# Scan pairs summed on VectorE, the instance norm in the block before, two biases as matmul rows, and new positions in the instruction order

**Profiler page.** How to read it: one execution, slowest core, us unless ns; L and a number is a source line. 1 busy time by engine, 2 the same in 40 slices (tenths; PEclk the granted TensorE clock), 3 DMA queues, 4 the chain that set the end, 5 groups by cost and what they waited for, 6 DMA issues and landing times. The chain is left out here.

```text
span 9555.7 us, 85286 instructions
## 1 busy us (share of the span) xinstructions
PE 7845.0 (82%) x30314; PEld 4979.6 (52%) x30314; DVE 6736.8 (70%) x9698; ACT 4709.8 (49%) x7615; POOL 1029.4 (11%) x1262
## 2 busy tenths in 40 slices
PE   5666888888879798797987788788887979877979
PEld 3232445654457445563456544565445744565458
DVE  6999668766787757876688766876678775783131
ACT  2444664456544475355753466445654457532421
POOL 1222001110111100110011100101101110010000
PEclk7888998999989899898998899998988989988989
DMA  2222112122121212212112211212112121121010
GB/s 73 72 67 74 49 51 63 50 59 53 50 68 48 71 39 54 65 47 66 51 52 64 61 52 51 64 45 61 53 50 68 49 70 43 49 66 33 21 37 16
DMA packets 195346, 518.87 MB, mean 54 GB/s; under 512 B 16078, under 2 KB 75098, under 8 KB 189114
## 3 DMA queue, kind: packets, MB, share of 16 engines
q1 hardware_dynamic: 194906, 513.20, 19.7%
HBM read 435.28 MB, written 77.86 MB: 54 GB/s over the span
## 5 line engine op out<-in xcount | busy, mean ns | idle before, releaser
L753 PE MATMUL psum<-scan_work,ident 128*128 128x384 f32 x4608 | 1920.7, 544 | 550.1 <-DVE scan_work L705 549.6
L720 DVE TENSOR_TENSOR_SCAN scan_work<-decay,state,scan_work 128x384 f32<-128x384 f32 x2304 | 2208.1, 999 | 2.4
L745 POOL COPY state<-scan_work 128x2 f32<-128x2 f32 x1152 | 1003.7, 871 | 7302.9 <-DVE scan_work L720 7302.9
L700 DVE TENSOR_TENSOR scan_work<-delta_u,b_and_c 128x768 f32<-128x768 f32 x1152 | 1089.5, 946 | 814.4 <-PE psum L753 633.9
L753 PEld LDWEIGHTS psum<-scan_work,ident 128*128 128x128 f32 x4608 | 915.0, 209 | 1273.6 <-DVE scan_work L705 744.0
L661 ACT ACTIVATE decay<-delta,A 128x384 f32<-128x384 f32 x2304 | 1226.8, 603 | 686.5 <-DVE scan_work L720 445.4
L705 DVE TENSOR_TENSOR scan_work<-scan_work,b_and_c 128x768 f32<-128x768 f32 x1152 | 1098.3, 953 | 104.5 <-DMA arena<-in_x 71.1
L1344 PE MATMUL psum<-arena,fc_idft 128*96 128x368 f32 (+1 forms) x2400 | 962.7, 485 | 102.0 <-ACT arena L1361 84.7
L1329 PE MATMUL psum<-arena,dft_fc 96*128 96x368 f32 (+1 forms) x2400 | 979.4, 494 | 69.9 <-PEq L220 61.3
L1361 ACT ACTIVATE arena<-psum,fc1b 128x368 f32<-128x368 f32 (+1 forms) x1200 | 656.8, 567 | 617.7 <-PE psum L1329 602.4
L1598 PEld LDWEIGHTS psum<-arena 96*96 96x96 f32 x6016 | 757.8, 164 | 117.2 <-issue 94.2
(11 more groups left out here) (161 smaller groups left out, 8913.5 us busy)
## 6 DMA issues: line engine op xcount, KB each, us to landing
b_and_c<-bc_scratch SPq DMA_DIRECT2D x384, 768.0 KB, 5.2
arena<-w_hat_scratch SPq DMA_DIRECT2D x8, 2304.0 KB, 13.5
arena<-w_minus_scratch SPq DMA_DIRECT2D x40, 432.0 KB, 4.1
fused_scratch<-gates SPq DMA_DIRECT2D x48, 288.0 KB, 2.9
arena<-fused_scratch SPq DMA_DIRECT2D x8, 1728.0 KB, 15.6
arena<-in_x SPq DMA_DIRECT2D x8, 1728.0 KB, 21.2
spec_in_scratch<-arena SPq DMA_DIRECT2D x48, 288.0 KB, 3.5
arena<-spec_out_scratch SPq DMA_DIRECT2D x16, 864.0 KB, 10.1
```

The source lines that it names most:

```text
L700: nc.vector.tensor_tensor(k.hw[:, n % 3, :, :], piece.du[:, m, :].unsqueeze(1).to_broadcast([128, 2, TT]), k.bc[:, p % 2, 0, :, :], ALU.mu ...
L720: nc.vector.tensor_tensor_scan(k.hw[:, n % 3, sub, :], k.a[:, n % DEEP, sub, :], k.hw[:, n % 3, sub, :], k.state[:, at:at + 1], ALU.mult, ...
L745: nc.gpsimd.tensor_copy(k.state[:, m * NS + 2 * p:m * NS + 2 * p + 2], k.hw[:, n % 3, :, TT - 1]).then_inc(kept, 1)
L753: last = nc.tensor.matmul(piece.acc[m][:, 0:TT], k.t["ident"][:], k.hw[:, n % 3, sub, :], start=p == 0 and sub == 0, stop=p == NS // 2 - 1 ...
```

**Old kernel.**

| | before |
|---|---|
| median of three runs | 9562.0 us (9558.09 to 9566.23) |
| the profiled execution's own time, and its span | 9557.61 us, 9555.7 us |
| busy: TensorE, its weight loads, VectorE, ScalarE, GpSimd | 82%, 52%, 70%, 49%, 11% |
| blocks one, three and six of an image in the loop | 225.9, 178.4, 178.0 us |
| VectorE adds or multiplies a row on 96x1152 (L1070, L1072, L1075) | mean 1.34 to 1.35 us; 4 a layernorm |
| VectorE convolution tap, 128x384 (L614) | mean 0.604 us, 1032 of them |
| TensorE granted clock over the span | 0.9 of full |

**Task.**

```python
# layer 0: selective scan over the 2304 points, 384 inner channels, 16 states
delta = softplus(dt + dt_b); A = -exp(A_log)
h = exp(delta * A) * h + (delta * u) * B        # for every channel and state, point after point
y = sum over states of (h * C) + u * D
fused = fuse_w @ (out_proj @ (layernorm(y) * g + b) * silu(z)) + fuse_b
x = x + (fused - mean) / sqrt(var + eps)        # instance norm: mean and var over the 48 x 48 points
# layer 1: masked 3 x 3 depthwise convolution (4 taps) whose taps come from the mean of x over the points
# layer 2: layernorm (n1_g, n1_b), fft2, a 2-16-2 MLP on each frequency, ifft2, residual; then layernorm + MLP
# layer 3: layernorm, 4 x 4 windows times a sedenion weight, gelu, @ proj_w + proj_b, residual; layernorm + MLP
```

**Patch.** In a block with n_added pairs, VectorE adds the two states of that many pairs (in place, 128x384), and TensorE gets one matmul for them in place of two. ADDED gives the number for each of the six blocks: 7, 24, 0, 24, 24, 8 of 24. The instance norm moves from the first block of an image to the last block before it, and the last block of the opening; the fused image stays in the arena across the barrier, so the MLP of that block writes its output over its residual, and the image is loaded to where that was. The bias of the first layernorm and the projection's bias become a row of a matmul: the stationary or moving operand has 98 rows instead of 96, with a row of ones. One third of the depthwise convolution of layer 0 runs on TensorE in block four too (CONV_ON_PE). All positions are new.

```diff
-def scan(k, piece, before=None, following=None, begun=False):
+def scan(k, piece, before=None, following=None, begun=False, n_added=0):
...
+    added = [n for n in range(N) if (n + 1) * n_added // N > n * n_added // N]
...
             nc.vector.tensor_tensor(k.hw[:, n % 3, :, :], k.hw[:, n % 3, :, :], k.bc[:, (n // ND) % 2, 1, :, :],
-                                    ALU.mult).then_inc(times_c, 1)
+                                    ALU.mult).then_inc(product if n in added else times_c, 1)
+
+        def states_added(n):
+            dve.wait_ge(product, added.index(n) + 1)
+            nc.vector.tensor_tensor(k.hw[:, n % 3, 0, :], k.hw[:, n % 3, 0, :], k.hw[:, n % 3, 1, :],
+                                    ALU.add).then_inc(times_c, 1)
...
+            yield (n + .4) / END
+            if n - 1 in added:
+                states_added(n - 1)
...
+        if N - 1 in added:
+            states_added(N - 1)
...
             p, m = divmod(n, ND)
             pe.wait_ge(times_c, n + 1)
-            for sub in range(2):
+            for sub in range(1 if n in added else 2):
                 last = nc.tensor.matmul(piece.acc[m][:, 0:TT], k.t["ident"][:], k.hw[:, n % 3, sub, :],
-                                        start=p == 0 and sub == 0, stop=p == NS // 2 - 1 and sub == 1)
+                                        start=p == 0 and sub == 0, stop=p == NS // 2 - 1 and (sub == 1 or n in added))
...
-def instance_norm_and_conv(k, b, loaded, ready):
...
+def instance_norm(k, ended, ready):
...
     def sync(sp):
-        yield 0
+        yield INSTANCE[0]
+        sp.wait_ge(ended.stored, 16)
+        after(sp, ready, "channels")
         sp.dma_start(fused, k.d["fused"]).then_inc(loaded, 16)
-        sp.dma_start(k.w2, k.d["w2"]).then_inc(w2_in, 16)
-        sp.dma_start(k.xres, k.d["x"][b].rearrange("(a p) n -> p a n", p=96)).then_inc(loaded, 16)
...
-        yield 0
-        dve.wait_ge(loaded, 32)
-        for mo in range(2):
-            for q in range(6):
-                yield .05 + .01 * q
-                c.inc(nc.vector.bn_stats(k.st[:, (mo * 6 + q) * 6:(mo * 6 + q) * 6 + 6], fused[:, mo, q * Q:q * Q + Q]))
+        for n in range(12):
+            mo, q = divmod(n, 6)
+            yield INSTANCE[1] + (INSTANCE[2] - INSTANCE[1]) * n / 14
+            if n == 0:
+                dve.wait_ge(loaded, 16)
+                after(dve, ready, "normed")
+            c.inc(nc.vector.bn_stats(k.st[:, n * 6:n * 6 + 6], fused[:, mo, q * Q:q * Q + Q]))
         dve.wait_ge(own, c.n)
...
-        yield .2
+        yield INSTANCE[2]
         dve.wait_ge(root, 1)
...
+
+    def scalar(act):
+        yield INSTANCE[2]
+        act.wait_ge(st, 1)
+        nc.scalar.activation(k.rs[:, 0:2], k.rs[:, 0:2], ACT.Sqrt, bias=k.eps[0:96, :]).then_inc(root, 1)
         for mo in range(2):
-            yield .3 + .05 * mo
-            dve.wait_ge(normed, mo + 1)
+            yield INSTANCE[2] + .02
+            act.wait_ge(rstd, 1)
+            nc.scalar.activation(fused[:, mo, :], fused[:, mo, :], ACT.Identity, bias=shift[:, mo:mo + 1],
+                                 scale=k.rs[:, mo:mo + 1]).then_inc(normed, 1)
+
+    return dict(sync=sync, scalar=scalar, vector=vector)
...
+def pooled_taps(k, b, ready):
...
+    def sync(sp):
+        yield 0
+        sp.dma_start(k.xres, k.d["x"][b].rearrange("(a p) n -> p a n", p=96)).then_inc(loaded, 16)
+        sp.dma_start(k.w2, k.d["w2"]).then_inc(w2_in, 16)
...
+        for mo in range(2):
+            yield .1 * mo
+            if mo == 0:
+                dve.wait_ge(loaded, 16)
             nc.vector.tensor_tensor(k.x1p[:, mo, 1:H + 1, 1:W + 1], fused[:, mo, :].rearrange("p (r c) -> p r c", c=W),
                                     k.xres[:, mo, :].rearrange("p (r c) -> p r c", c=W), ALU.add).then_inc(x1, 1)
...
     def scalar(act):
...
-            nc.scalar.activation(fused[:, 0, :].rearrange("p (r c) -> p r c", c=W), k.x1p[:, mo, 1:H + 1, 1:W + 1],
+            yield .2 + .2 * mo
+            act.wait_ge(x1, mo + 1)
+            nc.scalar.activation(fused[:, mo, :].rearrange("p (r c) -> p r c", c=W), k.x1p[:, mo, 1:H + 1, 1:W + 1],
                                  ACT.Copy, scale=1.0 / L, accum_out=k.pool[:, mo:mo + 1]).then_inc(pooled, 1)
...
     def tensor(pe):
-        yield .45
+        yield .55
...
             if g is not None:
                 part = dst[:, 6 * j:6 * j + 6, :]
                 nc.vector.tensor_tensor(part, part, row(g, 6), ALU.mult).then_inc(scaled, 1)
-                dve.wait_ge(scaled, j + 1)
-                nc.vector.tensor_tensor(part, part, row(b, 6), ALU.add).then_inc(shifted, 1)
...
     def sync(sp):
         yield .9
-        sp.wait_ge(biased, 4)
+        after(sp, before, "statistics")
...
             if n % 3 == 0:
-                pe.wait_ge(norm["shifted"], n // 3 + 1)
+                pe.wait_ge(norm["scaled"], n // 3 + 1)
...
             nc.tensor.matmul(k.P[0:96, n % 4, 0:Q], k.t["row_f"][:],
-                             k.xn[:, 2 * n:2 * n + 2, :].rearrange("p w c -> p (w c)"), start=True, stop=True).then_inc(mm, 1)
...
             for kc in range(2):
-                last = nc.tensor.matmul(k.P[0:96, n % 4, 0:C], k.yg[:, kc, w, :], k.t["proj"][:, kc, :],
+                last = nc.tensor.matmul(k.P[0:96, n % 4, 0:C], yg[:, w, :] if kc == 0 else k.yg[:, 1, w, :],
+                                        k.t["proj"][:, 0, :] if kc == 0 else k.t["proj"][0:96, 1, :],
...
-SHARES = ((9.6, 24.8, 6.9, 34.6, 34.8, 0),
-          (0, 100, 0.2),
-          (1.3, 26.6, 20, 18.1, 36.8, 0),
-          (2.8, 48.3, 10.6, 15.4, 41.8, 0.9),
-          (2.1, 149.9, 19, 0),
-          (0, 14, 97.7, 2.8))
-LAG = (0.035, 0.003, 0.026, 0.04, 0.059, 0.006)
-BEND = (0.21, 0, 0.21, -0.32, -0.06, 0.37)
-SIDE = ((0, 45, 46.3, 6.5),
+SHARES = ((12, 20.3, 14.5, 30.7, 34.8, 0),
+          (0, 100, 0),
+          (1.3, 26.6, 21.2, 11.4, 36.8, 2.4),
+          (2.4, 48.3, 10.6, 13.5, 41.8, 1.6),
+          (0.1, 122.3, 45.1, 2.8),
+          (0, 14, 129.1, 4.7))
+LAG = (0.039, -0.006, 0.044, 0.043, 0.076, 0.007)
+BEND = (0.29, -0.02, 0.19, -0.32, -0.26, 0.33)
+SIDE = ((0.7, 45, 44.2, 6.5),
         (0, 45, 48.2, 5),
-        (7.8, 55.4, 42.4, 5),
-        (12.4, 44.9, 50.8, 0),
-        (0, 45, 50, 2.5),
-        (3, 57.2, 60.3, 2.2))
-
-
-CONV_ON_PE = (0,)
-
...
+ADDED = (7, 24, 0, 24, 24, 8)
+INSTANCE = (0.605, 0.715, 0.903)
+
+
+CONV_ON_PE = (0, 3,)
...
+    k.together(*piece_streams(k, work, ps[0], ps[NT - 1], (ps[1], 1)), instance_norm(k, ps[NT - 1], {}))
...
-        norm_3=lambda first, end: layer_norm(k, ready, k.xT, k.xn, windows=k.cw, add_bias=PROJ_B, store=k.d["resid"]),
...
-        mlp_out=lambda first, end: channel_mlp(k, ready, first, end, k.cm, k.xT, k.xn, "f1", "f1b", "f2", store=k.d["out"][b]))
...
+        if n == NT - 1 and scanned is not None:
+            pieces.append(instance_norm(k, ps[NT - 1], ready))
...
-        k.fin = part(96, 0, 2, L)
-        k.xres = part(96, M, 2, L)
+        k.fin = part(96, M, 2, L)
+        k.xres = part(96, 0, 2, L)
...
+        k.bias_below_xn = part(98, M, WH, C)
...
+        k.ones_below_yg = part(98, WS, WH, 96)
...
-        proj=halves(i["L3_conv_proj_w"]),
+        proj=np.concatenate([halves(i["L3_conv_proj_w"]), np.stack([i["L3_conv_proj_b"], np.zeros(C, np.float32)])[None],
+                             np.zeros((1, 2, C), np.float32)]),
+        n1_bias=np.tile(i["L2_conv_n1_b"], WH)[None],
```

More of the change, by code:

```diff
@@ L389, in setup_sedenion @@
     nc, d = k.nc, k.d
-    loaded, w_ready, b_mm, tmp_s, stored = k.sems(5)
+    loaded, w_ready, b_mm, tmp_s, stored, below = k.sems(6)
     ar = k.arena
@@ L398, in sync @@
         yield 0
+        sp.dma_start(k.arena[97:98, 4608:9216], d["n1_bias"]).then_inc(below, 16)
         sp.dma_start(ws, d["wsed"]).then_inc(loaded, 16)
@@ L408, in sync @@
         sp.wait_ge(stored, 32)
+        sp.wait_ge(below, 17)
     def vector(dve):
@@ L414, in link @@
             dve.wait_ge(tmp_s, own.inc(ins))
+        yield .05
+        nc.vector.memset(k.arena[96:97, 4608:9216], 1.0).then_inc(below, 1)
         for mo in range(2):
@@ L751, in tensor, with finish @@
             pe.wait_ge(times_c, n + 1)
-            for sub in range(2):
+            for sub in range(1 if n in added else 2):
                 last = nc.tensor.matmul(piece.acc[m][:, 0:TT], k.t["ident"][:], k.hw[:, n % 3, sub, :],
-                                        start=p == 0 and sub == 0, stop=p == NS // 2 - 1 and sub == 1)
+                                        start=p == 0 and sub == 0, stop=p == NS // 2 - 1 and (sub == 1 or n in added))
             last.then_inc(summed, 1)
     return dict(sync=sync, gpsimd=gpsimd, tensor=tensor, scalar=scalar, vector=vector)
-def finish(k, piece, work, fused_read=None):
+def finish(k, piece, work):
     nc, v = k.nc, k.t["vec384"]
     (mean_mm, cent, sq, var_mm, root, rstd, z_mm, z_done, norm, affine, gate, out_mm, out, stored) = k.sems(14)
```

(112 more changed lines are left out.)

9 lines of the change are left out of this document (5 added, 4 removed).

**Forecast.** TensorE was taken to bound blocks two and five, VectorE block four, a chain block one. Seven images at -41 us (-287), last image -15 and opening +10 made -292: 9562 to 9270 us, range 9120 to 9430.

**Effect.** The edit saved 3.4% of the run time.

| | before | after |
|---|---|---|
| median of three runs | 9562.0 us (9558.09 to 9566.23) | 9237.72 us (9234.33 to 9240.91) |
| ratio to before, 95% interval | | 0.9661 (0.9639 to 0.9683) |
| profiled execution: own time, span | 9557.61, 9555.7 us | 9237.72, 9235.9 us |

324 us less; 292 were forecast.

A forecast was written before the change was run, and what follows sets the result against it.

The forecast's parts named there:

- Block one: First block: norm gone starts the masked convolution some 20 us earlier; with bias adds and 7 pairs less, -17 us.
- The doubt that later work would follow the earlier start less than fully: Block one: convolution starts some 20 us earlier, but work after it follows less than fully; -17 us counted.
- the step that failed: Block two: TensorE bounds it, busy 162.0 of 178.4 us at clock 0.99; 24 pairs added on VectorE give -13 us.
- the 20 us of which the 13 were a part: Blocks two and five: with 24 pairs, up to 20 us less TensorE; waits remain, so -13 counted in block two.
- the named danger: Blocks two and five: freed TensorE idles, clock falls from 0.99 towards 0.85, eating their gain; 9730 us in all; slower 0.05.
- Block four: Fourth block: VectorE bounds it; 13 us of adds meet bias adds and nine convolution taps taken off; -2 us.
- Block five: Fifth block: TensorE bounds it, 24 pairs leave it, VectorE then comes close at 145 us; -9 us.
- Block six: Sixth block: about 7 us of VectorE come in, 8 pairs go out; 0 us.
- The opening: Opening before the image loop: forecast to grow by 10 us.
- The last image: Last image, with no scan beside it: forecast -15 us.
- The seventh image: One of seven images, each forecast at -41 us, the sum over its six blocks.
- Block three: Third block: no change forecast, 0 us.

**Why the prediction was right in the sum and wrong in its parts.**

**What moved the time.** Taking the instance norm and the bias adds of two layernorms out of the chains of blocks one and four is the main cause. With those two steps alone, the positions of before and no pair added, the kernel took 9368.5 us, some 190 us less than before, and most of it in block one, 24.4 us shorter in each image of the loop. With everything else of the change and the norm back in block one it took 9375.6 us, 138 more than after; with only the biases back on VectorE 9318.3, 81 more. The other 131 us of the 324 belong to the pairs added on VectorE and the new positions jointly: the adds at the old positions gave 9361.9, the new positions without adds 9380.7, both 9237.7 us (the convolution on TensorE in block four was in all three). At the old positions the adds took 1.6 and 3.6 us from blocks two and five and gave 2.7 and 5.3 to blocks one and six; adds in blocks two, four and five alone were not run.

**Block one: right, under-sized.** The forecast was -17 us because the convolution would start some 20 us earlier; it starts 17 us earlier (44 instead of 61 us into the block) and the block is 25.2 us shorter. The doubt that later work would follow the earlier start less than fully was not needed: 18.5 us came back with the norm, and 5.4 with the bias adds, which is what the four adds cost VectorE. (With the norm, the positions of before were put back in blocks one and six too.)

**Block two: the step that failed.** The prediction took TensorE for the engine that bounds block two, because it was busy 162 of 178 us at full clock, and booked -13 us for 24 sums fewer. The block fell by 1.8 us. ScalarE was busy too, 134 of 178 us, with 36 loads of its function tables, since the scan's Exp and the frequency chunks' Gelu alternate; each chunk is a matmul, a Gelu and a matmul again, over three banks of PSUM. TensorE's relief was also smaller than the 20 us of which the 13 were a part. The sums took 14.3 us less; the chunks' own matmuls took 3.6 more at the lower clock (134.7 to 138.3), and TensorE as a whole 9.5 less. The sums in block two (count; busy us, mean ns; idle ahead), before and then after:

```profile
L753 PE MATMUL psum<-scan_work,ident 128*128 128x384 f32 x96 | 35.0, 486 | 0.0
```

```profile
L768 PE MATMUL psum<-scan_work,ident 128*128 128x384 f32 x48 | 20.7, 513 | 5.4 <-DVE scan_work L715 5.4
```

What TensorE no longer did became waiting: it idled 24.8 us in place of 16.4. The largest new wait, 5.4 us, is for the new adds on VectorE (L715); the waits for ScalarE grew by about 3, counting those not shown. From the two lists of TensorE's waits in block two (waiting engine, its line, releaser; us in total, times, longest), before and then after:

```profile
PE psum L1344 <- ACT arena L1361: 8.2, 8, 2.2
PE psum L792 <- ACT scan_rstd L832: 1.0, 1, 1.0
```

```profile
PE psum L1382 <- ACT arena L1399: 11.1, 7, 3.8
PE psum L768 <- DVE scan_work L715: 5.4, 4, 2.0
PE psum L807 <- ACT gates L851: 3.4, 1, 3.4
```

With Exp in place of Gelu in that block alone, 24 loads of 1.28 us fewer, and TensorE's 445 records as they were, the block fell to 163.7 us, by 13.8 us, about what the removal of 24 sums was to bring. The wait for the new adds stayed (5.9 us); that for the chunks' activation nearly went:

```profile
PE psum L1382 <- ACT arena L1399: 2.3, 1, 2.3
```

So with the adds in, the alternation with ScalarE holds the block; Exp without the adds was not run. The Trainium skill, on its page "ScalarE: Activation LUTs" under "Rules for kernel authors", advises to group functions by table set; this run, which removes switches rather than groups them, agrees, with those 13.8 us.

**The clock: a third of the named danger came.** The prediction's way to the other side had TensorE's clock in blocks two and five fall from 0.99 towards 0.85. It fell to 0.94 in both. Windows of block two by eighths, the second, third and last, before and then after:

```profile
2295.10:2317.40 22.30, 20.55 (x63) 10.87 (x63) 13.66 (x14) 18.46 (x25) 1.02 (x2) 1.00 0.13 35
2317.40:2339.70 22.30, 19.96 (x62) 10.64 (x61) 12.63 (x17) 20.00 (x30) 1.27 (x3) 1.00 0.13 36
...
2428.90:2451.20 22.30, 15.81 (x50) 8.55 (x50) 5.54 (x7) 14.03 (x21) 0.00 (x0) 0.99 0.27 73
```

```profile
2241.50:2263.70 22.20, 18.59 (x57) 9.47 (x55) 14.37 (x18) 20.11 (x28) 2.13 (x3) 1.00 0.10 36
2263.70:2285.80 22.10, 18.78 (x49) 10.08 (x50) 11.58 (x17) 18.33 (x27) 2.06 (x3) 0.85 0.01 6
...
2374.50:2396.70 22.20, 14.17 (x37) 7.50 (x36) 6.15 (x8) 12.63 (x19) 0.00 (x0) 0.79 0.17 53
```

Before, the granted clock was 0.99 or 1.00 (2.4 GHz) in all but the first eighth. After, TensorE idles 3.6 us of the second eighth, and part of the third runs at 1.2 GHz (mean 0.85): it is busy as long there as in the eighth ahead with 49 records, not 57. The Trainium skill, "TensorE: Matmul & The Clock Gate", section "HAM oscillation", has idle gaps throttle TensorE; the trace agrees in direction, with 0.85 and 0.79. How much TensorE idles in a stretch does not decide it alone: the last eighth before idles 6.5 of 22.3 us and stands at 0.99.

What the clock costs can be read where images of one kernel differ in it. Block two of the kernel before, two of its six images, and then with the adds at the old positions, two images:

```profile
1142.19:1321.46 179.27, 162.91 (x493) 86.96 (x493) 113.19 (x139) 134.13 (x203) 16.21 (x25) 0.99 0.16 45
5669.89:5851.91 182.02, 165.40 (x493) 88.14 (x493) 112.98 (x139) 134.09 (x203) 15.43 (x25) 0.97 0.16 44
```

```profile
2249.84:2425.95 176.11, 150.72 (x445) 78.26 (x445) 123.82 (x163) 134.16 (x203) 23.55 (x25) 0.97 0.16 46
5579.44:5761.02 181.58, 157.67 (x445) 80.92 (x444) 123.71 (x163) 134.28 (x203) 23.55 (x25) 0.93 0.15 44
```

The records are the same within each pair; TensorE is busy 2.5 and 7.0 us longer at the lower clock, and the block is 2.8 and 5.5 us longer. At the same 0.97, the 24 adds are worth 5.9 us here. So the lower clock took back a part of what the adds brought in block two; how much of it in the kernel after was not isolated. The adds are not the only way to it: with no adds and the new positions the clock was 0.97 in five of the six images.

**Block four: right cause in part, under-sized.** The prediction had VectorE bound the fourth block. In the kernel after that holds: with the four bias adds back it grew by 5.5 us for 5.0 us of VectorE. At the old positions and without adds it holds by half: there the same adds taken off gave 2.4 us (200.1 to 197.7) for 5.1 of VectorE. Booked were -2 us, measured -7.6, although VectorE's busy time rose (174.7 to 176.0 us). With the convolution back on VectorE the block stood at 195.2 (+2.7), with no adds at 197.1 (+4.6): at the new positions the adds helped even here, where the engine that does them is the busiest (at the old ones the block took 197.7 without and 197.3 with them). VectorE's longest wait in that block shows why; it is the next pair's inputs waiting for TensorE's sums to free their slot (waiting engine, line, releaser; us in total, times, longest), without the adds (an image of 195.8 us) and then in the kernel after:

```profile
DVE scan_work L705 <- PE psum L768: 18.8, 10, 3.3
```

```profile
DVE scan_work L705 <- PE psum L768: 6.6, 6, 2.0
```

VectorE works 10.6 us more with the adds (165.4 to 176.0) and waits 12.2 us less for the sums, of which TensorE has half as many (its busy time fell from 150.0 to 139.7 us). The forecast charged the adds in full and left this wait out.

**Block five: right.** Booked -9, measured -8.5, for 8.8 us less of TensorE. TensorE's list there is the densest (1004 records, idle for 6.0 of 169.7 us), and without the adds the block took 171.2 us. But it needed the positions: with adds at the old ones it took 166.0.

**Block six: the prices of the norm and of the adds missed.** Booked 0, with the norm's 7 us of VectorE in and 8 pairs out; measured +6.0. With the norm and biases alone it stood at 182.0 (+4.2), at the same clock as before (0.95): 7 us of VectorE and 6 of ScalarE came in and were hidden only in part. The 8 adds gave nothing: without them the block took 182.8. With the norm out of the block again, the positions of before and the 8 adds kept, it still took 182.6, 4.8 more than before, at a clock of 0.90. One image of that run:

```profile
2952.43:3135.22 182.79, 156.61 (x620) 108.70 (x620) 136.00 (x205) 97.73 (x149) 25.95 (x25) 0.90 0.16 48
```

TensorE has 16 records fewer there than before and is busy as long (156.7 us before). So the adds cost this block at the old positions about what the norm did.

**Around the loop.** The opening grew by 13 us (booked 10). The last image gave 30 us, booked 15: nothing stands beside its chain, so the norm's 21 us and the biases' 10 (with them back on VectorE it took 743.8 us against 733.4) come out in full. The seventh image gave 56, booked 41; what its last three blocks gained beyond the others was not followed.

So the sum per image was hit by luck (-41 booked, -39.6 measured by the block medians): 17 us were booked too favourably, 11 in block two and 6 in block six, and 16 went the other way, 8 in block one, 6 in block four and 3 in block three. Block three's came with the new positions: 175.4 us with them and no adds, 178.1 at the old ones.

**What to carry to other kernels.**

Read the first engine's waits before booking its saved time: a block in which TensorE is busy nine tenths but passes every chunk through ScalarE and back can be held by ScalarE, and 24 loads of function tables fewer were worth 13.8 us there where 24 sums fewer on TensorE came with 1.8. Price the clock with the work: block two took 179.3 us at 0.99 and 182.0 at 0.97 with the same instructions. Take latency chains out of a block's start first: the norm and eight adds moved made about 190 of 324 us at the old positions. Work moved between engines and the order in which it is issued have to be tried together: each alone gave nothing measurable here (9361.9 and 9380.7 us against 9368.5), both 131 us; and an undo of one part of such a pair overstates what that part is worth alone.

**What the runs showed of the hardware that was not expected.**

A change of the activation function costs ScalarE 1.28 us for the table load, and no visible idle time beside it: the 18 loads at L1399 had 0.6 us of idle ahead of them in all. The timeline of ScalarE at the start of block two of the kernel after has each activation begin within 0.02 us of the load's end:

```profile
2218.97 1.28 ACT L1399 ACT_TABLE_LOAD   x1 [0.27 <-PEq L220]
2220.26 1.03 ACT L1399 ACTIVATE arena<-psum,fc1b 128x368 f32<-128x368 f32 x2
2221.31 1.28 ACT L666 ACT_TABLE_LOAD   x1
2222.61 2.13 ACT L666 ACTIVATE decay<-delta,A 128x384 f32<-128x384 f32 x4
```

The Trainium skill, "ScalarE: Activation LUTs", section "What ACT_TABLE_LOAD costs", gives about 1283 ns for the load, as here, and adds about 1380 ns of drain for a switch, which no row here shows; the measurement decides. Removing 24 loads of block two took 31 us off ScalarE's busy time (136.7 to 105.6), which is 24 x 1.28.

A matmul over 98 rows instead of 96 cost nothing that the blocks show: with the norm and biases alone, block five, which holds the projection, took 169.6 us with 98 rows and 169.5 before with 96, and in that run the projection's matmuls over 98 and over 96 rows both had a mean of 342 ns.
